# Graph attention passes: run maxima picked as three bfloat16 parts instead of one float32 product

## The edit

The masked run ends (8 heads and the flag, float32) are cut into three bfloat16 pieces on VectorE: the upper half of the float32 word, the upper half of what is left, and the rest. TensorE multiplies each piece with the bfloat16 one-hots and sums the three in PSUM: 24 bfloat16 matmuls a step in place of 8 float32 ones. `upper` is a view of the upper 16 bits that is in the kernel already. `pick` waits for the arrival of the bfloat16 one-hots instead of their widening, and the load of new ones waits for `pick`. The `picked` semaphore starts at 4 instead of 2, and the waits on it are shifted to match.

```diff
--- before.py
+++ after.py
@@ -1592,6 +1592,7 @@
         took, packed, turn_passed = st.sem("took"), st.sem("packed"), st.sem("turn_passed")
         runs_in, dhot_in = ring_sem(st, "runs_in", RING), ring_sem(st, "dhot_in", RING)
         turned, scanned, backed, masked, flagged, picked = (st.sem(s) for s in ("turned", "scanned", "backed", "masked", "flagged", "picked"))
+        ends_cut, ends_parted = st.sem("ends_cut"), st.sem("ends_parted")
         penal, offered, best, shown, sloped, local = (st.sem(s) for s in ("penal", "offered", "best", "shown", "sloped", "local"))
         raised, fallen, topped, split, parted = (st.sem(s) for s in ("raised", "fallen", "topped", "split", "parted"))
         faded, fade_kept, scaled, added = st.sem("faded"), st.sem("fade_kept"), st.sem("scaled"), st.sem("added")
@@ -1600,7 +1601,8 @@
         msg = ring_sb(st, "msg_s", TWO, [P, BATCH, wide])
         dhot = ring_sb(st, "dhot", RING, [P, BATCH * P], BF16)
         runs, run_max = ring_sb(st, "runs", RING, [ROWS, P]), ring_sb(st, "run_max", TWO, [ROWS, P])
-        ends = ring_sb(st, "ends_s", TWO, [P, BATCH, HEADS + 1])
+        ends, ends_rest = (ring_sb(st, s, TWO, [P, BATCH, HEADS + 1]) for s in ("ends_s", "ends_rest"))
+        ends_low = ring_sb(st, "ends_low", TWO, [P, BATCH, HEADS + 1], BF16)
         pen, cand = ring_sb(st, "pen", TWO, [P, BATCH]), ring_sb(st, "cand", TWO, [P, BATCH, HEADS])
         al_d, new, rest, fall = (ring_sb(st, s, TWO, [P, PAIR, HEADS]) for s in ("al_d", "new", "rest", "fall"))
         near = ring_sb(st, "near", TWO, [P, PAIR, HEADS])
@@ -1631,7 +1633,11 @@
                     sp.wait_ge(dst_rows, n.total(1, 1))
                     sp.dma_start(dhot[q][:, :].unsqueeze(1), m.dst_hots[:, n.step(), :]).then_inc(dhot_in[q], 16)
 
-                pipeline(sp, (0, hots.load(sp)), (0, load_runs), (0, load_dhot))
+                def load_hots(n):
+                    sp.wait_ge(picked, n.total(1, 1))
+                    hots.load(sp)(n)
+
+                pipeline(sp, (0, load_hots), (0, load_runs), (0, load_dhot))
 
             @block.scalar
             def _(act):
@@ -1646,7 +1652,7 @@
                         ins = act.activation(parts[q][:, g, :, 0:HEADS], m.dst_parts[:, ds(b, 1), :, :]
                                              .rearrange("p o k h -> p (o k) h"), ACT.Copy)
                     ins.then_inc(shown, 1)
-                    act.wait_ge(picked, n.total(1, 1))
+                    act.wait_ge(picked, n.total(1, RING - TWO + 1))
                     act.activation(ends[q][:, :, HEADS:HEADS + 1], m.run_end[:, n.items()].unsqueeze(2), ACT.Copy).then_inc(flagged, 1)
 
                 def pack(n):
@@ -1685,9 +1691,18 @@
                 def run_ends(n):
                     q = n.of(TWO)
                     dve.wait_ge(backed, n.total(1, TWO + 1))
-                    dve.wait_ge(picked, n.total(1, 1))
+                    dve.wait_ge(picked, n.total(1, RING - TWO + 1))
                     dve.tensor_tensor(ends[q][:, :, 0:HEADS], back_ps[:, 0:ROWS].rearrange("p (b h) -> p b h", b=BATCH),
                                       spread(m.run_end[:, n.items()], HEADS), ALU.mult).then_inc(masked, 1)
+
+                def cut_ends(n):
+                    q = n.of(TWO)
+                    dve.wait_ge(masked, n.total(1, 2))
+                    dve.wait_ge(flagged, n.total(1, 1))
+                    dve.tensor_tensor(ends_rest[q][:, :, :], ends[q][:, :, :], upper(ends[q][:, :, :]), ALU.subtract).then_inc(ends_cut, 1)
+                    dve.wait_ge(ends_cut, n.total(1, 1))
+                    dve.tensor_tensor(ends_low[q][:, :, :], ends_rest[q][:, :, :], upper(ends_rest[q][:, :, :]), ALU.subtract)\
+                        .then_inc(ends_parted, 1)
 
                 def maxima(n):
                     q = n.of(TWO)
@@ -1695,7 +1710,7 @@
                     first = n.turn is None and n.total(1, 0) == 0
                     ids = blocks_of(nc, dve, m, n, 0 if first else PAIR)
                     earlier[:], ids = ids[:-PAIR], ids[-PAIR:]
-                    dve.wait_ge(picked, n.total(1, TWO + 1))
+                    dve.wait_ge(picked, n.total(1, RING + 1))
                     dve.tensor_scalar(pen[q][:, :].unsqueeze(2), view[:, :, HEADS:HEADS + 1], -1.0, -FAR, ALU.add, ALU.mult)\
                         .then_inc(penal, 1)
                     dve.wait_ge(penal, n.total(1, 1))
@@ -1781,7 +1796,7 @@
                 dve.sem_inc(topped, 1)
                 dve.sem_inc(added, PAIR)
                 dve.sem_inc(fade_kept, TWO)
-                pipeline(dve, (2, maxima), (1, scan), (2, logits), (1, run_ends), (2, keep_fade), (3, add(0)), (2, messages),
+                pipeline(dve, (2, maxima), (1, scan), (2, logits), (1, run_ends), (1, cut_ends), (2, keep_fade), (3, add(0)), (2, messages),
                          (3, add(1)))
 
             @block.tensor
@@ -1802,13 +1817,14 @@
 
                 def pick(n):
                     q = n.of(TWO)
-                    hots.wait(pe, n)
-                    pe.wait_ge(masked, n.total(1, 2))
-                    pe.wait_ge(flagged, n.total(1, 1))
+                    pe.wait_ge(hots.hot_in[n.q], n.count(16, 16))
+                    pe.wait_ge(ends_parted, n.total(1, 1))
                     pe.wait_ge(offered, n.total(1, 1))
+                    pieces = upper(ends[q][:, :, :]), upper(ends_rest[q][:, :, :]), ends_low[q]
                     for j in range(BATCH):
-                        ins = pe.matmul(pick_ps[:, j * (HEADS + 1):(j + 1) * (HEADS + 1)], hot[n.q][:, j, :], ends[q][:, j, :],
-                                        start=True, stop=True)
+                        for k, piece in enumerate(pieces):
+                            ins = pe.matmul(pick_ps[:, j * (HEADS + 1):(j + 1) * (HEADS + 1)], hots.half[n.q][:, j, :], piece[:, j, :],
+                                            start=k == 0, stop=k == PARTS - 1)
                     ins.then_inc(picked, 1)
 
                 def dst_gather(n):
@@ -1837,7 +1853,7 @@
 
                 pe.sem_inc(turned, RING)
                 pe.sem_inc(backed, TWO)
-                pe.sem_inc(picked, TWO)
+                pe.sem_inc(picked, RING)
                 pe.sem_inc(dst_rows, RING)
                 pe.sem_inc(summed, PAIR * RING)
                 pipeline(pe, (1, turn), (3, sums(0)), (2, dst_gather), (1, turn_back), (3, sums(1)), (1, pick))
```

## The program it belongs to

```python
def _gat(x, src, dst, W, a_src, a_dst, bias, n_nodes):
    H, C = a_src.shape
    xw = (x @ W).reshape(n_nodes, H, C)
    al_s = jnp.einsum('nhc,hc->nh', xw, a_src)
    al_d = jnp.einsum('nhc,hc->nh', xw, a_dst)
    logits = jax.nn.leaky_relu(al_s[src] + al_d[dst], LRELU_SLOPE)
    m = jax.lax.stop_gradient(jax.ops.segment_max(logits, dst, num_segments=n_nodes))
    e = jnp.exp(logits - m[dst])
    denom = jax.ops.segment_sum(e, dst, num_segments=n_nodes)
    alpha = e / denom[dst]
    out = jax.ops.segment_sum(alpha[:, :, None] * xw[src], dst, num_segments=n_nodes)
    return out.reshape(n_nodes, H * C) + bias
```

## The kernel as it stood

| what | value |
|---|---|
| time, median of 3 runs | 9019.01 us (9017.46 to 9033.86) |
| the profiled execution, its own time | 9017.44 us |
| its span | 9015.6 us |
| TensorE matmul busy | 6466.6 us, 72% |
| TensorE weight load busy | 5688.6 us, 63% |
| VectorE busy | 4271.7 us, 47% |
| ScalarE busy | 1978.2 us, 22% |
| GpSimd busy | 6074.9 us, 67% |
| pick, line 1810: matmul / weight load | 974.4 us / 1033.5 us, 5472 of each |
| sums, line 1833: matmul / weight load | 1872.2 us / 1372.0 us, 5472 of each |
| destination product, line 1823: matmul / weight load | 268.6 us / 250.0 us, 8208 of each |
| pick, from its first to its last instruction | 3841.5 to 7730.9 us |

### Profiler output for the unedited kernel

How to read it: one execution, slowest core, us unless ns; L and a number is a source line. 1 busy time by engine, 2 the same in 40 slices (tenths; PEclk the granted TensorE clock), 3 DMA queues, 4 the chain that set the end, 5 groups by cost and what they waited for, 6 DMA issues and landing times. The chain is left out here.

```text
span 9015.6 us, 144258 instructions
## 1 busy us (share of the span) xinstructions
PE 6466.6 (72%) x37299; PEld 5688.6 (63%) x37300; DVE 4271.7 (47%) x12350; ACT 1978.2 (22%) x5277; POOL 6074.9 (67%) x6396
## 2 busy tenths in 40 slices
PE   3555566666665666578888878888878888677766
PEld 3555556666644444367777667777678888566665
DVE  4444433333331111266666566666655655444444
ACT  2333321111122222222222222222122222111111
POOL 4777757777747777376666376666467777277776
PEclk7666666556567777766666766677755555566666
DMA  4555543333323333255555355554344444254443
GB/s 130 168 169 169 169 118 92 93 93 91 78 76 91 93 91 93 63 160 149 149 151 152 96 161 148 147 150 147 95 114 114 115 114 113 68 132 131 132 131 104
DMA packets 774634, 1092.82 MB, mean 121 GB/s; under 512 B 389184, under 2 KB 429441, under 8 KB 774161
## 3 DMA queue, kind: packets, MB, share of 16 engines
q0 software_dynamic: 233760, 503.07, 22.2%
q1 hardware_dynamic: 540784, 588.70, 21.5%
HBM read 1016.16 MB, written 75.04 MB: 121 GB/s over the span
## 5 line engine op out<-in xcount | busy, mean ns | idle before, releaser
L680 POOL DMA_INDIRECT gat_rows<-xw_table,gat_index x2736 | 2584.6, 945 | 1411.7 <-issue 1058.0
L1833 PE MATMUL bank<-gat_msg_s,gat_hot 128*128 128x264 f32 (+1 forms) x5472 | 1872.2, 513 | 9.6 <-DVE gat_msg_s L1747 9.1
L1833 PEld LDWEIGHTS bank<-gat_msg_s,gat_hot 128*128 128x128 f32 x5472 | 1372.0, 292 | 255.1 <-issue 13.2
L892 PE MATMUL bank<-gcn_rel,gcn_rhot 100*128 100x64 f32 x3648 | 745.4, 390 | 898.7 <-DVE gcn_rhot L847 898.7
L892 PEld LDWEIGHTS bank<-gcn_rel,gcn_rhot 100*128 100x128 f32 x3648 | 714.0, 300 | 940.9 <-issue 475.3
L680 POOL DMA_INDIRECT att_rows<-pre_table,att_index x912 | 860.6, 944 | 412.5 <-issue 269.1
L680 POOL DMA_INDIRECT msg_rows<-pre_table,msg_index x912 | 862.2, 945 | 376.0 <-issue 276.1
L680 POOL DMA_INDIRECT gcn_rows<-in_x,gcn_index x912 | 885.1, 971 | 334.2 <-issue 272.4
L680 POOL DMA_INDIRECT gcn_rows<-x_table,gcn_index x912 | 878.6, 963 | 331.6 <-issue 277.3
L1810 PEld LDWEIGHTS bank<-gat_ends_s,gat_hot 128*128 128x128 f32 x5472 | 1033.5, 283 | 40.5 <-issue 3.2
L1810 PE MATMUL bank<-gat_ends_s,gat_hot 128*128 128x9 f32 x5472 | 974.4, 316 | 2.2 <-DVE gat_ends_s L1689 2.2
(11 more groups left out here) (279 smaller groups left out, 8390.4 us busy)
## 6 DMA issues: line engine op xcount, KB each, us to landing
gcn_ids<-rel_rows SPq DMA_DIRECT2D x228, 400.0 KB
gat_hot_half<-edge_hots SPq DMA_DIRECT2D x342, 256.0 KB
gat_dhot<-dst_hots SPq DMA_DIRECT2D x342, 256.0 KB
gcn_dst<-dst_rows SPq DMA_DIRECT2D x114, 512.0 KB, 6.9
gat_rows<-xw_table,gat_index POOLq DMA_INDIRECT x2736
edge_hots<-gcn_hot_half SPq DMA_DIRECT2D x114, 256.0 KB, 2.1
dst_hots<-gcn_dhot SPq DMA_DIRECT2D x114, 256.0 KB, 3.9
gcn_hot_half<-edge_hots SPq DMA_DIRECT2D x114, 256.0 KB
```

What stands on the lines that cost most here:

```text
L680: pool.indirect_dma_start(self.rows[n.q][:, j, :], None, self.table, bass.IndirectOffsetOnAxis(ap=self.index[n.q][:, j:j + 1], axis=0))\
L892: ins = pe.matmul(rel_ps[q][:, j * DIM:(j + 1) * DIM], rhot[q][:, j * P:(j + 1) * P], rel[:, :], start=True, stop=True)
L1833: ins = pe.matmul(sum_ps[g][:, 0:wide], hot[n.q][:, g * GROUP + j, :], msg[q][:, g * GROUP + j, :], start=j == 0, stop=j == GROUP - 1)
```

## Timing with the edit

Run time stayed within half a per cent, up by 0.21%.

| what | before | after |
|---|---|---|
| time, median (25 runs each) | 9021.88 us | 9043.1 us |
| range of the runs | 9011.03 to 9034.74 us | 9032.69 to 9050.39 us |
| span of the profiled execution | 9015.6 us | 9040.8 us |
| TensorE matmul busy | 6466.6 us | 5806.4 us |
| TensorE weight load busy | 5688.6 us | 4951.8 us |

The kernel after is slower by a ratio of 1.0021, with a 95% interval of 1.0015 to 1.0027. That is clear of noise, but small: 21 us of some 9000 us. TensorE lost 660 us of work and the time did not fall.

The account below looks back on a forecast made before the run. A TensorE-VectorE ring through the pick was taken to bound the first two passes, above the gathers' 10.0 us floor; 2 x 114 steps x 0.9 us = 205 us, 9019 - 205 = 8814 us, range 8770 to 8890.

Parts of the forecast that it names:

- The first two passes are bound by a ring of TensorE and VectorE through the pick: First two softmax passes, about 11.0 us a step: pick ends, VectorE works out maxima, then destination product, half the sums, next pick.
- VectorE's round grows from 9.5 to 9.9 us: VectorE's round, from the maxima to the last add, 9.5 us, grows to about 9.9 us with two more operations.
- The pick loses 2.0 to 2.6 us: TensorE's pick: 24 bfloat16 matmuls of 9 columns replace 16 float32 passes of 2.85 us on average, saving 2.0 to 2.6 us.
- The two operations of the cut take 0.23 us each: VectorE, before the messages: two more operations the size of the run-end product, 0.23 us each.
- The flags were written a step earlier, so no stall: The flags the cut waits for were written a whole step earlier, so no stall was expected there.
- 10.0 us a step, the rate of GpSimd's gathers, is a floor: All three softmax passes: GpSimd's back-to-back gathers, about 1.25 us each, eight to a step, allow no step below 10.0 us.
- the forecast of 10.15 us: First two passes: the ring lands on the gathers' floor or just above it, 10.15 us a step instead of 11.0 to 11.1.
- TensorE's round is 10.1 to 10.3 us at the low clock: TensorE's transpose, sums, destination product, turn back and pick, with hand-overs: 10.1 to 10.3 us; below 10.0 us at high clock.
- The third pass should not move: Third softmax pass: at 10.0 us a step it already stands on the gathers' floor, so no change was expected.
- The strongest way to the other side is a late flag that delays VectorE by over 2 us a step: Rival: late flag or end part makes VectorE bound all three passes at 11.2 us, about 9180 us; slower given 0.03.

## Review

### Why the prediction was wrong

The main cause: in the wide attention passes, the first two, the step is set by VectorE's own round, and that round is longer than its operations add up to. Between the last add and the maxima its queue loads four block numbers into registers, and VectorE stands still for 1.2 to 2.3 us. With the load left out, the kernel after took 8752.97 us in place of 9043.1 us; with it moved to where the messages cover it in three steps of four, and nothing left out, 8798.07 us; with it doubled, 9667.12 us. The shorter pick took about 2 us a step from TensorE, but it had held VectorE up for only 0.2 us a step more than the load did (mean gap ahead of the maxima 1.82 us before, 1.64 us after). The cut of the run ends into three pieces put two operations on VectorE's round, 0.52 us together. So the round became longer.

- "The first two passes are bound by a ring of TensorE and VectorE through the pick": this step failed. It rested on a row in which VectorE stood idle for 2.58 us until the pick ended. The pick came last in that wait, but the load stood in the same gap and would have kept VectorE for 1.2 to 2.3 us of it. With the shorter pick none of the gaps ends with the pick any more; all of them are "issue", time in which nothing that the profile shows was waited for. The kernel before without the load took 8758.7 us with its float32 pick, 6 us more than the kernel after without the load: the float32 pick by itself left room for a step of 10.06 us, where the kernel before took 11.15 us.
- "VectorE's round grows from 9.5 to 9.9 us": this is the term that was mis-sized. The 9.5 us from the maxima to the last add were read rightly, 4605.98 to 4615.45 us before, but a round ends where the next begins. That was at 4616.65 us, and the mean round was 11.15 us before and 11.36 us after. The forecast counted the operations and not the gap that closes the round.
- "The pick loses 2.0 to 2.6 us": right. It takes 0.83 us, against 2.85 us on average before. TensorE's busy time in a wide stretch fell from 178 to 145 of 200 us, and part of what it gained it spends waiting, 3.25 us ahead of the destination product in one step.
- "The two operations of the cut take 0.23 us each": right by the operation, 0.26 us each with the distance to the next, but the forecast let them vanish under the gathers' rate. With the new pick and without the cut (the two lower pieces replaced by zeros) the kernel took 8944.32 us, ratio 0.9895 to the kernel before (0.9874 to 0.9915). So the new pick alone is worth 1.05%, and the cut takes back 1.0021/0.9895 = 1.27%. That is the whole balance: a little more is paid than was won.
- "The flags were written a step earlier, so no stall": right. The cut starts 0.26 us after the start of the run ends, right behind them.
- "10.0 us a step, the rate of GpSimd's gathers, is a floor": it held. The kernels after and before without the load reach 10.04 and 10.06 us in the wide passes. With the load where it was the wide passes never came down to it, so the forecast of 10.15 us was wrong by 1.2 us a step.
- "TensorE's round is 10.1 to 10.3 us at the low clock": not the bound in the kernel after without the load, where the step is 10.04 us at a granted clock of 0.80, with TensorE busy for 147 of 200 us.
- "The third pass should not move": nearly. It went from 10.12 to 10.00 us a step and gave back 14.5 us. Either change alone does that: the new pick with the load in place gives 10.00 us, the float32 pick without the load 9.99 us. Why the kernel with both was 0.12 us above the gathers' rate was not run apart. The wide passes lost 36.5 us.
- "The strongest way to the other side is a late flag that delays VectorE by over 2 us a step": the engine was the right one, the price was not. No flag came late; the plain half microsecond of the cut on VectorE's round was enough.

### What to carry to other kernels

An idle gap that ends with a releaser doesn't belong to that releaser alone: before you count on a shorter wait, find the same engine's gaps at that place in steps where nothing was waited for (here 1.19 us before the change) and look in the instruction order for what stands in them. The shortest gap is only a lower bound of that cost: here it was 1.19, 1.82 or 2.29 us by the place in the loop. Close every engine's round from one start to the next start of the same operation; the sum of its operations is only a lower bound. Where registers are loaded for dynamic addresses, issue the load behind a long operation; here that took the kernel after from 9043.1 to 8798.07 us. Ahead of a wait it may be hidden as well, which no run here tried.

### What the runs showed of the hardware

- A load of four numbers into VectorE's registers shows as no busy time and costs 1.19 us of gap when it stands between two short operations; a second one behind it makes the gap 2.79 us. Behind a product of 2.35 us and ahead of an add it costs nothing that the timeline shows. The Trainium skill, in "DMA: Bandwidth & Descriptors", section "Latency and other measured facts", gives `tensor_load` a floor of about 600 ns. The profile has no record of the load here, so that it is this instruction isn't shown; its gaps, 1.19 us and more for four numbers, are above that figure, and no run shows a single number loaded by itself.
- In the first step of a loop turn the gap with the load is 2.29 to 2.31 us in place of 1.19 us, and a doubled load makes it 4.40 us. Two steps later, with no turn of the loop between, it is 1.82 us, so the turn isn't all that lengthens it. In the kernel after without the load the timeline between 4600 and 4680 us shows no gap ahead of the maxima, in the first step of a turn either. What holds the load up in these two steps was not run apart.
- TensorE's granted clock was not lower with less work: 0.74 between 4200 and 4400 us after against 0.69 before; between 4800 and 5000 us 0.70 before, 0.75 after, 0.79 after without the cut, and 0.66 in the kernel before with the cut. Each is a mean over stretches at 1.2 and at 2.4 GHz.
